# Curvature stage on one Trainium2 core: the clip of H's argument moves to GpSimd, the step's clip to ScalarE, and every engine gets a new order

**Profile.** The page is one execution under the profiler, slowest core; times in us unless marked ns, Lnnn a source line. Parts: engine busy times, 40 slices in busy tenths (PEclk is TensorE's granted clock), DMA queues, the critical chain, the costliest instruction groups (busy, mean ns, idle before and its releaser), DMA issues.

```text
span 727.1 us, 22818 instructions
## 1 busy us (share of the span) xinstructions
PE 636.2 (88%) x10128; PEld 390.7 (54%) x10128; DVE 412.8 (57%) x635; ACT 330.8 (45%) x622; POOL 237.4 (33%) x250
## 2 busy tenths in 40 slices
PE   5997899999995567787898899999999999999996
PEld 3784685466452234444555455556565656555562
DVE  5730000078043412322344379999999999999997
ACT  1310000051000001111222279989899899888984
POOL 1000000010010400000000067868777777767773
PEclk9999799999998778999999999999999999999999
DMA  9999999999999999999995454434444444444331
GB/s 371 427 391 415 428 427 425 427 427 424 430 426 421 428 428 425 426 427 428 426 423 221 110 148 111 122 103 123 108 126 110 129 108 125 112 115 120 98 94 60
DMA packets 33963, 201.66 MB, mean 277 GB/s; under 512 B 5504, under 2 KB 6928, under 8 KB 23632
## 3 DMA queue, kind: packets, MB, share of 16 engines
q1 hardware_dynamic: 33088, 198.53, 71.5%
q10 hardware_dynamic: 672, 1.41, 0.5%
q0 software_dynamic: 112, 0.32, 0.1%
HBM read 164.98 MB, written 1.84 MB: 229 GB/s over the span
## 4 chain that ended last, share of the span: by engine, by line
PE 41%; DMA 25%; DVE 16%; ACT 12%; issue 6%; SPq 0%; DVEq 0%; ACTq 0%
DMA ring<-wout_w 15%; PE bank L592 9%; PE bank L402 8%; PE bank L418 7%; PE bank L526 4%; PE bank L471 4%; DVE ring L956 3%; PE bank L600 3%; DMA ring<-wqk_p 3%; DMA ring<-wout_p 3%; DMA ring<-wv_w 3%; PE bank L552 3%; DVE ring L943 2%; ACT ring L1084 2%; DVE ring L960 2%
## 5 line engine op out<-in xcount | busy, mean ns | idle before, releaser
L592 PE MATMUL bank<-ring 32*32 32x480 f32 x4800 | 275.3, 569 | 1.2 <-issue 0.5
L600 PE MATMUL bank<-ring 32*32 32x480 f32 x1600 | 194.5, 566 | 1.2 <-ACT ring L1081 0.8
L592 PEld LDWEIGHTS bank<-ring 32*32 32x32 f32 x4800 | 129.4, 103 | 27.3 <-issue 15.9
L1143 POOL TENSOR_TENSOR ring<-ring 128x480 f32<-128x480 f32 x40 | 48.9, 1223 | 175.0 <-DVE ring L929 175.0
L418 PE MATMUL bank<-ring,small 128*32 128x256 f32 x1152 | 79.0, 422 | 30.6 <-DMA ring<-wout_w 24.9
L600 PEld LDWEIGHTS bank<-ring 32*32 32x32 f32 x1600 | 77.8, 103 | 44.6 <-issue 21.1
L418 PE MATMUL bank<-ring,xw 128*32 128x256 f32 x1024 | 62.1, 401 | 13.8 <-DMA ring<-wv_w 13.8
L418 PEld LDWEIGHTS bank<-ring,small 128*32 128x32 f32 x1152 | 39.1, 118 | 61.3 <-issue 27.8
L1154 POOL TENSOR_TENSOR ring<-ring 128x480 f32<-128x480 f32 x40 | 48.6, 1216 | 62.3 <-DVE ring L956 62.3
L592 PE MATMUL bank<-reg_a,ring 32*32 32x480 f32 x480 | 54.9, 565 | 13.2 <-DVE ring L951 12.6
L764 DVE SCALAR_TENSOR_TENSOR reg_a<-bank,prm 128x512 f32<-128x512 f32 x4 | 2.8, 691 | 101.6 <-PE bank L478 101.6
(11 more groups left out here) (190 smaller groups left out, 981.7 us busy)
## 6 DMA issues: line engine op xcount, KB each, us to landing
ring<-wv_w SPq DMA_DIRECT2D x32, 2048.0 KB, 28.4
ring<-wout_w SPq DMA_DIRECT2D x30, 2048.0 KB, 36.5
ring<-reg_a SPq DMA_DIRECT2D x60, 204.0 KB, 2.6
ring<-wqk_p SPq DMA_DIRECT2D x4, 2048.0 KB, 18.8
ring<-wqk_w SPq DMA_DIRECT2D x4, 2048.0 KB, 18.9
ring<-reg_a SPq DMA_DIRECT2D x60, 136.0 KB, 2.7
ring<-wv_p SPq DMA_DIRECT2D x2, 2048.0 KB, 18.8
ring<-wout_p SPq DMA_DIRECT2D x2, 2048.0 KB, 21.9
```

Source lines behind the costliest of these rows:

```text
L592: last = te.matmul(bank[QUAD * j:QUAD * (j + 1), field, 0:NF], mat(m, (j + t) % NCH), whole[at_, 2 + off:S + off, :], start=(n == 0), stop ...
L600: last = te.matmul(bank[at_, to, 0:NF], mat(m, j), from_[at_, :], start=start, stop=stop, skip_group_check=True)
L1143: p.tensor_tensor(cxy[q], f01[q][:, 0:NF], f01[q][:, NF:2 * NF], ALU.mult).then_inc(po["cxy"], 1)
```

**Old kernel.**

- time, median of 3: 730.33 us
- profiled execution, span: 727.1 us
- TensorE matmul busy: 636.2 us (88%)
- VectorE busy: 412.8 us (57%)
- ScalarE busy: 330.8 us (45%)
- GpSimd busy: 237.4 us (33%)

**Task.**

```python
def _derivs(u):
    ux = _dwconv(u, SOBEL_X)
    uy = _dwconv(u, SOBEL_Y)
    uxx = _dwconv(ux, SOBEL_X)
    uxy = _dwconv(ux, SOBEL_Y)
    uyy = _dwconv(uy, SOBEL_Y)
    c = lambda t: jnp.clip(t, -10.0, 10.0)
    return (c(ux), c(uy), c(uxx), c(uxy), c(uyy))
...
def step(u, _):
    ux, uy, uxx, uxy, uyy = _derivs(u)
    g2 = ux * ux + uy * uy
    denK = jnp.maximum(1.0 + g2, EPS)
    K = jnp.clip((uxx * uyy - uxy * uxy) / (denK * denK + EPS), -5.0, 5.0)
    denH = jnp.sqrt(1.0 + g2 + EPS)
    H = ((1.0 + uy * uy) * uxx - 2.0 * ux * uy * uxy + (1.0 + ux * ux) * uyy) / (2.0 * denH ** 3 + EPS)
    H = jnp.clip(H, -5.0, 5.0)
    diff = jnp.clip(alpha * K + beta * H, -1.0, 1.0)
    u = u + DT * diff
    u = jnp.pad(u[:, :, 1:-1, 1:-1], ((0, 0), (0, 0), (1, 1), (1, 1)), mode='edge')
    return (u, None)
...
u, _ = jax.lax.scan(step, x, None, length=TIME_STEPS)
return 0.7 * u + 0.3 * x
```

**Modification.** H's argument (half of `kh`) is clipped by one GpSimd instruction in place of two ScalarE ones. The step's clip, a VectorE instruction on a PSUM bank and a part of the next one, becomes two ScalarE ramps, from the bank and back to it; VectorE's update of the image then reads it with one instruction. The banks of the two first derivatives are exchanged (uy first), and of the two outer second derivatives. TensorE's terms have a new order, and two terms of UYY go to the head of the next slot. VectorE, ScalarE and GpSimd have new orders; the loops of VectorE and ScalarE are written out. Constants that are no longer used are gone. The core of the diff (it leaves out names of semaphores, buffers and constants, and the loops):

```diff
--- before.py
+++ after.py
...
@@ -604,64 +600,64 @@
...
                 q, n = k % 2, 1 - k % 2
                 i, c = (k - 1) // NCH, (k - 1) % NCH
-                first, new, old, older = i == 0, k <= SLOTS, 1 < k <= SLOTS + 1, k > 2
-                ux, uy, h_sum = bank_set(q), bank_set(q) + 1, bank_set(n) + 1
-                uxy, uyy, uxx = MIXED, OUTER, OUTER + 1
-                if new:
-                    if first:
-                        te.wait_ge(ld_u[c], 16)
-                        te.wait_ge(ac["u_in"], min(c // 2 + 1 + (c == 1), 2))
-                        te.wait_ge(ve["u_in"], min((c + 1) // 2 + (c == 2), 2))
-                    else:
-                        te.wait_ge(po["pad"], k - NCH)
-                    if older:
-                        te.wait_ge(ve["khk"], k - 2)
-                        te.wait_ge(ve["khh"], k - 2)
-                    stencil(ux, c, 0, first, UX, 0)
-                    te.wait_ge(ld_turn[0][c], 32 * (i + 1))
-                    stencil(uy, c, 1, first, UY, 0)
-                    stencil(ux, c, 0, first, UX, 1)
-                    stencil(uy, c, 1, first, UY, 1)
-                    te.wait_ge(ld_turn[1][c], 32 * (i + 1))
-                    if old:
-                        te.wait_ge(ve["clipxy"], k - 1)
-                    stencil(uxy, c, 2, first, UXY, 0)
+                i_old, c_old = (k - 2) // NCH, (k - 2) % NCH
+                first, first_old, new, old, older = i == 0, i_old == 0, k <= SLOTS, 1 < k <= SLOTS + 1, k > 2
+                uy, ux, h_sum = bank_set(q), bank_set(q) + 1, bank_set(n) + 1
+                uxy, uxx, uyy = MIXED, OUTER, OUTER + 1
+                if old:
+                    stencil(uyy, c_old, 3, first_old, UYY, 3)
+                    stencil(uyy, c_old, 3, first_old, UYY, 4).then_inc(pe["fld2"], 1)
                 if older:
                     te.wait_ge(po["clip_k"], k - 2)
                     if k > 3:
                         te.wait_ge(ve["u"], k - 3)
                     add(STEP, ALPHA, clip_k[q], True, False)
                 if new:
+                    if first:
+                        te.wait_ge(ld_u[c], 16)
+                        te.wait_ge(ac["u_in"], min(c // 2 + 1 + (c == 1), 2))
+                        te.wait_ge(ve["u_in"], min((c + 1) // 2 + (c == 2), 2))
+                    if older:
+                        te.wait_ge(ve["khk"], k - 2)
+                    te.wait_ge(ld_turn[0][c], 32 * (i + 1))
+                    stencil(uy, c, 1, first, UY, 0)
+                    stencil(uy, c, 1, first, UY, 1)
+                    te.wait_ge(ld_turn[1][c], 32 * (i + 1))
+                    if old:
+                        te.wait_ge(ve["clipxy"], k - 1)
+                    stencil(uxy, c, 2, first, UXY, 0)
+                    if not first:
+                        te.wait_ge(po["pad"], k - NCH)
+                    if older:
+                        te.wait_ge(ve["khh"], k - 2)
+                    stencil(ux, c, 0, first, UX, 0)
+                    stencil(uxy, c, 2, first, UXY, 1)
+                if older:
+                    te.wait_ge(po["clip_h"], k - 2)
+                    add(STEP, BETA, clip_h[q], False, True).then_inc(pe["step"], 1)
+                if new:
+                    stencil(ux, c, 0, first, UX, 1)
                     stencil(uy, c, 1, first, UY, 2).then_inc(pe["fld1"], 1)
-                    stencil(uxy, c, 2, first, UXY, 1)
                     te.wait_ge(ld_turn[2][c], 32 * (i + 1))
                     if old:
                         te.wait_ge(ve["clip2"], k - 1)
                     stencil(uyy, c, 3, first, UYY, 0)
-                if older:
-                    te.wait_ge(ac["clip_h"], k - 2)
-                    add(STEP, BETA, clip_h[q], False, True).then_inc(pe["step"], 1)
-                if new:
+                    stencil(uxy, c, 2, first, UXY, 2)
+                    stencil(uxy, c, 2, first, UXY, 3).then_inc(pe["fldxy"], 1)
                     stencil(uxx, c, 1, first, UXX, 0)
-                    stencil(uxy, c, 2, first, UXY, 2)
-                    stencil(uyy, c, 3, first, UYY, 1)
+                    stencil(uxx, c, 1, first, UXX, 1)
                 if old:
                     te.wait_ge(ve["outer"], k - 1)
                     add(h_sum, ONE, ab[n][:, 0:NF], True, False)
                 if new:
-                    stencil(uxx, c, 1, first, UXX, 1)
-                    stencil(uxy, c, 2, first, UXY, 3).then_inc(pe["fldxy"], 1)
-                    stencil(uyy, c, 3, first, UYY, 2)
+                    stencil(uyy, c, 3, first, UYY, 1)
                 if old:
                     add(h_sum, ONE, ab[n][:, NF:2 * NF], False, False)
-                if new:
-                    stencil(uxx, c, 1, first, UXX, 2)
-                    stencil(uyy, c, 3, first, UYY, 3)
-                if old:
                     te.wait_ge(po["cross"], k - 1)
                     add(h_sum, MINUS_TWO, cross[n], False, True).then_inc(pe["hn"], 1)
                 if new:
-                    stencil(uyy, c, 3, first, UYY, 4).then_inc(pe["fld2"], 1)
+                    stencil(uyy, c, 3, first, UYY, 2)
+                    stencil(uxx, c, 1, first, UXX, 2)
...
@@ -919,45 +911,40 @@
...
-            def slot_step(k, q, c, new, old, older, first=False, done=()):
-
-                n = 1 - q
+            def slot_step(k):
+
+                q, n = k % 2, 1 - k % 2
+                new, old, older = k <= SLOTS, 1 < k <= SLOTS + 1, k > 2
                 two = lambda a_: a_.rearrange("p (x n) -> p x n", x=2)
-                step = bank[:, STEP, 0:NF]
                 if new:
                     v.wait_ge(pe["fld1"], k)
                     v.tensor_scalar(two(f01[q]), pair(q), 10.0, -10.0, ALU.min, ALU.max).then_inc(ve["clip1"], 1)
-                if older:
-
-                    v.wait_ge(pe["step"], k - 2)
-                    v.tensor_scalar(step, step, five_ab[:, 1:2], DT, ALU.subtract, ALU.min).then_inc(ve["clipd"], 1)
-                    v.wait_ge(ve["clipd"], k - 2)
-                    if first and k - 2 <= NCH:
-                        v.wait_ge(ac["x3"], k - 2)
-                    inner = u[c][:, 2 * B:S * B]
-                    v.scalar_tensor_tensor(inner, step, -DT, inner, ALU.max, ALU.add).then_inc(ve["u"], 1)
+                    v.wait_ge(pe["fldxy"], k)
+                    v.tensor_scalar(mix[q], bank[:, MIXED, 0:NF], 10.0, -10.0, ALU.min, ALU.max).then_inc(ve["clipxy"], 1)
                 if old:
                     v.wait_ge(po["num"], k - 1)
                     v.wait_ge(ac["invk"], k - 1)
                     v.tensor_tensor(kh[n][:, 0:NF], num[n], pair(n)[:, 0, :], ALU.mult).then_inc(ve["khk"], 1)
+                if older:
+
+                    v.wait_ge(ac["high"], k - 2)
+                    if k - 2 <= NCH:
+                        v.wait_ge(ac["x3"], k - 2)
+                    inner = u[(k - 3) % NCH][:, 2 * B:S * B]
+                    v.scalar_tensor_tensor(inner, bank[:, STEP, 0:NF], DT, inner, ALU.subtract, ALU.add).then_inc(ve["u"], 1)
                 if new:
-                    v.wait_ge(pe["fldxy"], k)
-                    v.tensor_scalar(mix[q], bank[:, MIXED, 0:NF], 10.0, -10.0, ALU.min, ALU.max).then_inc(ve["clipxy"], 1)
+                    v.wait_ge(ac["p2"], k)
+                    v.wait_ge(ac["sqr"], k)
+                    v.scalar_tensor_tensor(slope[q], pair(q)[:, 1, :], 1.0, p2[q], ALU.add, ALU.add).then_inc(ve["slope"], 1)
                 if old:
                     v.wait_ge(pe["hn"], k - 1)
                     v.wait_ge(ac["invh"], k - 1)
                     v.tensor_tensor(kh[n][:, NF:2 * NF], pair(n)[:, 1, :], inv_h[n], ALU.mult).then_inc(ve["khh"], 1)
-                for x in done:
-                    finish(x)
                 if new:
                     v.wait_ge(pe["fld2"], k)
                     v.tensor_scalar(two(f34[q]), bank[:, OUTER:OUTER + 2, 0:NF], 10.0, -10.0, ALU.min, ALU.max).then_inc(ve["clip2"], 1)
-
-                    v.wait_ge(ac["p2"], k)
-                    v.wait_ge(ac["sqr"], k)
-                    v.scalar_tensor_tensor(slope[q], pair(q)[:, 1, :], 1.0, p2[q], ALU.add, ALU.add).then_inc(ve["slope"], 1)
                     v.wait_ge(ve["clip2"], k)
                     v.scalar_tensor_tensor(two(ab[q]), pair(q), 1.0, two(f34[q]), ALU.add, ALU.mult).then_inc(ve["outer"], 1)
...
@@ -1065,21 +1050,20 @@
                              ACT.Relu, bias=par("conv_b")[:, layer:layer + 1]).then_inc(ac["conv"], 1)
...
-            def slot_step(k, q, new, old):
-
-                n = 1 - q
+            def slot_step(k):
+
+                q, n = k % 2, 1 - k % 2
+                new, old = k <= SLOTS, 1 < k <= SLOTS + 1
                 if new:
                     a.wait_ge(ve["clip1"], k)
                     a.activation(p2[q], f01[q][:, 0:NF], ACT.Square).then_inc(ac["p2"], 1)
                     a.activation(pair(q), f01[q].rearrange("p (x n) -> p x n", x=2), ACT.Square).then_inc(ac["sqr"], 1)
```

(55 more changed lines are left out.)

**Effect.** Change in run time: -0.67%.

| | before | after |
|---|---|---|
| median time, same chip | 730.84 us (4 runs) | 725.81 us (4 runs, 724.91 to 726.89) |
| ratio | | 0.9933, 95% interval 0.991 to 0.9955 |
| profiled span | 727.1 us | 723.1 us |

What follows compares the result with a forecast made beforehand. TensorE's new order was to bind at about 7.55 us a slot (nine steps, 7.3 us, plus 0.2 to 0.3 for full steps), 0.27 us above 7.28; times 40, 11 us more: 741 us, range 716 to 754.

Steps and rivals of the forecast that it cites:

- VectorE binds the slot before: Curvature stage, kernel before: VectorE, busy 13.87 of 14.60 us in two slots, sets the slot of 7.28 us, TensorE close behind.
- TensorE's new order binds, and the freed VectorE doesn't show: Curvature stage after: TensorE binds at about 7.55 us a slot; VectorE's 0.72 us less work doesn't show.
- nine steps of 0.81 us, 7.3 us: TensorE's new order, one slot: terms of one rotation follow directly, blocked terms hold the queue, nine steps of 0.81 us.
- full steps cost 0.2 to 0.3 us more: TensorE's new order: full steps add perhaps 0.2 to 0.3 us a slot to the 7.3 us of the nine steps.
- a slot before lasts 7.28 us, and there are 40: Curvature stage, kernel before: a slot lasts 548.50 - 541.22 = 7.28 us, and there are 40.
- The way to the other side that I named: TensorE's queue passes terms with busy tiles; VectorE and ScalarE set 6.7 us slots, about 707 us; chance of faster 0.27.

**Why the prediction had the wrong sign.**

I forecast 741 us, slower by 11; the kernel went from 730.84 to 725.81 us. That TensorE's new order would set the slot was right. Two terms of the sum were wrong, one by 10 us and one by 4.7 us, against an effect of 5 us. Two lines of the kernel before bear on the first and the third point, from the timelines of VectorE and of TensorE:

```profile
558.66 1.16 DVE L929 TENSOR_SCALAR ring<-bank 128x960 f32<-128x960 f32 x1 [0.33 <-PE bank L592]
```
```profile
541.68 0.69 PE L592 MATMUL bank<-ring 32*32 32x480 f32 x5
```

- **That VectorE binds the slot before.** Not shown. VectorE was busy 13.87 of 14.60 us in two slots, but it waited 0.33 us a slot for TensorE's first derivatives, and TensorE 0.53 us for VectorE's product for H's argument; TensorE's whole order, that product and TensorE's first term also make a ring (a closed chain) of 7.28 us. To test it I put TensorE's old order into the changed kernel; it took 755.48 us, because VectorE's new order waits for UXY under the old one. So that run doesn't tell how much 0.7 us less on VectorE is worth.
- **That after, TensorE's new order binds, and the freed VectorE doesn't show.** Right. From 440 to 700 us TensorE's weight loads wait 2.8 us in all for other engines and transfers, and VectorE has 2 us to spare in two slots. Moving a single UYY term behind two others, with nothing else changed, took the profiled span from 723.1 to 716.0 us, and the time to 0.9851 of the kernel before, where the change has 0.9933.
- **That the new order is nine steps of 0.81 us, 7.3 us, since a blocked term holds up the queue.** The total is right: 7.31 us. The parts are not all so. From the add of K to the first UX term it is 1.38 us where the count has 0.81, and from the second UX term to the first add of H's sum it is 1.23 us where the count has 1.62; and the moved UYY term gained 0.21 us a slot, not a step of 0.81. So nine steps as such are not shown, only the sum, and that the sum fits so closely may be luck. Nor does the queue hold up everything. Of the four matmuls of the first UXY, whose tiles were free, three start at 542.22 to 542.27 us, behind the second UY (542.08). The fifth matmul in the line of 541.68, where a term has four, starts at 541.81; I read it as UXY's fourth, since the tiles of UX and UY were busy. It is ahead of the second UX (542.03) and of the second UY, and so it is in 38 of the 40 slots. The Trainium skill, page "TensorE: Matmul & The Clock Gate", section "The mechanism", says that matmuls start in program order: "strict FIFO, no reordering". The trace agrees for the three, and not for the one.
- **That full steps cost 0.2 to 0.3 us more.** Wrong, and the larger error: 0.25 us times 40 slots are 10 of the 11 us that I forecast. The loss that I had seen in the order before did not carry over to the new one; the sum of the bare steps was the slot.
- **That a slot before lasts 7.28 us, and there are 40.** Wrong, and this gave the sign. I took one steady slot for the mean and so put late slots at nothing. Eleven of 38 slots were late, by more than 0.15 us, and the mean was 7.41 us. Against 7.28 us the new slot of 7.31 would cost 1 us; against the mean it gains 3.7 us of the 4.0 us between the two profiled spans.
- **The way to the other side that I named, a queue that passes blocked terms, slots of 6.7 us, about 707 us,** did not happen either: the slots are 7.31 us.

The main cause of the gain: TensorE's new order took away the late slots. Before, eleven of 38 slots were late, 4.9 us in sum, and in ten of them TensorE's weight loads stood still for 0.5 to 1.1 us without waiting for any engine; after, the slots add up to 0.2 us over their median. With TensorE's old order the late slots stay: eleven in the kernel before, seven when only the loops of VectorE and ScalarE were written out (728.04 us against 728.53), five when the old order was put into the changed kernel (slots of 8.06 us). With its new order there are one or two: in the changed kernel, in it with one UYY term moved, and in the kernel before with the new TensorE order alone, which had slots of 7.64 us (738.93 us). So it is shown that the late slots come with TensorE's old order.

That they are waits for code is read from the trace: all ten stand-stills lie whole blocks of 256 instructions apart, and end 2.2 to 3.1 us after a packet of TensorE's instruction queue starts. In the kernel before TensorE came to these edges 1.3 to 2.2 us after the last packet's start; in the kernel after, the packet that its next block needs had started 3.2 us or more before, as I read the packets. That this is so because the new order uses up its code more evenly is argued: the old order packed its terms into some 6.5 us of a slot and then waited, the new one spreads the same instructions over 7.3. What the moved clips and the new orders of the other engines bought is that they fit the new TensorE order: with them it runs at 7.31 us a slot, and without them at 7.64.

**What to carry to other kernels.**

Take the mean slot over the whole stage, not one steady slot: the spread of one repeated instruction's starts showed stalls here that one slot's timeline did not. TensorE's order and the other engines' orders were one design here: the one alone made this kernel 1.4% slower, the other alone 3.7%. A full TensorE row is not yet a TensorE that binds; move one term and see. Ask of a shortened order which chain closes next; here it was GpSimd's clip of K, one term further on.

**What the runs showed of the hardware that was not expected.**

TensorE, running straight-line code, stood still without waiting for any engine, 20 times for 0.5 to 1.5 us: ten times in the kernel before, seven with the loops written out, three with the old order in the changed kernel. All lie on one grid of 256 instructions, read as the edges of code blocks, and six of the other ten on edges where the kernel before stood still too. Which edges are hit is not wholly explained: with the old order in the changed kernel, two edges that TensorE reached 2.1 us after a packet's start were passed, one with 0.09 us of idle time and one with 0.72. A float32 term on 32x32 tiles takes two passes of 0.40 us; one matmul in 38 of 40 slots started ahead of two terms that stand before it in the program; and inside one slot gaps between terms were 0.57 us longer and 0.39 us shorter than a count of whole steps gives, with the same sum.
